# Expert sums by position: plain scatters and a VectorE addition in place of accumulating scatters

## The chip, the cores and the metric

The kernel runs on one core of one Trainium2 chip. The metric is the device time of one execution in microseconds (us). The kernel before takes 1779.52 us (median of 3 runs, 1778.25 to 1780.33).

## The reference, cut to what matters

An image (32 images of 196 patches) and a text (77 tokens) are turned into rows of 192 numbers, pass one attention layer with a feed-forward part, and then a mixture of experts. 273 tokens by a batch of 32 give the rows; padded, they are 23 steps of 384 rows = 8832 rows. The part around the change:

```python
s = scores + gate_b                       # 8 experts, 4 groups, 2 groups kept
_, idx = jax.lax.top_k(s, K)              # K = 2: a first and a second choice
w = jnp.take_along_axis(original_scores, idx, axis=1)
h = (x @ W1[e] + B1[e]) * (x @ W3[e] + B3[e])
expert_e = swiglu(h) @ W2[e] + B2[e]      # 192 -> 2 x 96 -> 96 -> 192
out[row] = row + shared_ffn(z) + w0 * expert_idx0(z) + w1 * expert_idx1(z)
```

Here z is the normalised row. The output of a row is thus a sum of three parts: the residual with the shared expert's output, the first choice's output, and the second choice's.

## The kernel before, in words

The kernel has three phases. The embedding phase makes the patch rows. The attention phase (`attention_phase`) is a software pipeline of 23 + 3 steps over 384 rows each. In step `i` the engines work on the front part (projections, scores) of rows `i`, the back part (attention output, feed-forward) of rows `i - 1`, the normalisation and shared expert (`ra`) of rows `i - 2`, and the choice of experts with the scatter (`rb`) of rows `i - 3`. Each engine's instructions stand in the order in which `step` of that engine issues them, and semaphores tie the engines together. The last steps have fewer parts, since no new rows come in: step 25, the last, has only the `rb` part.

In the `rb` part VectorE (DVE) ranks the scores (`choose_scores`, `choose_groups`, `choose_experts`), TensorE (PE) counts the rows per expert (`ranks`), and DVE turns the counts into two row numbers per token (`positions`, `idx`): its place in the list of its first expert, and its place in that of its second. GpSimd (POOL) then writes the row's payload (256 columns of z, the row's own number in column `IDX`, and two weights) to both places of the DRAM buffer `pay` by six indirect DMAs (`scatter`, L1189). Each expert's list is thus contiguous, and the two choices ("slots") lie in two halves. After the last step DVE makes a table of the lists (`table`), SP and ACT fill up each of the 16 lists by 128 padding rows (L757, L1160), and a barrier of all engines ends the phase. The residual rows with the shared expert's output (`hres`) are written by SP to the output (`out`, L742) when they are ready.

The expert phase (`expert_phase`) goes through 152 tiles of 128 list rows, as 76 pairs; the first 38 pairs are slot 0, the others slot 1. For a pair `q` SP loads two payload tiles (L1642) into a ring of 8 pairs; PE turns them (`e_turn`), ACT and DVE split them in parts (`e_high`, `e_low`), PE multiplies (`e_mains`, L1679 to L1683), ACT and DVE form the gated product (`e_product`, `e_gated`), PE turns it and multiplies again (`e_turn_g`, `e_second`), and ACT scales the result by the row's weight into `m_ys` (L1752). POOL then adds the tile to the rows of `out` by an indirect DMA with `compute_op=ALU.add` (L1766), two for a pair; the row numbers come from column `IDX` of the payload. A place of the ring is free again when these two have landed (`added`). Before the first scatter of slot 1, POOL waits for all of slot 0, since both add to the same rows.

In this phase the program order of DVE for a pair is: `e_product(q)` (L1794, L1796, L1797), `e_low(q + 2)` (L1785, L1786), `e_gated(q)` (L1801, L1805). That of ACT is: the copy for the product (L1732), the sigmoid (L1735), `e_high(q + 2)` (L1722), the copy of the turned gate (L1742), `m_ys` (L1752).

Of the kernel before, what the change touches and what calls it, by code (L numbers as in the profile page):

```python
# [7 lines left out]
F32 = mybir.dt.float32  # L8
# [35 lines left out]
IDX, WGT = 256, 257  # L44
# [498 lines left out]
def attention_phase(nc, block, T, hs, pay, out, pre, rt, places, head, embed):  # L543
# [25 lines left out]
    TAB_STEPS = 10  # L569
    rel_d = nc.dram_tensor("rel_d", (4 * TILES * SEQ * (PITCH - 1) + PITCH,), F32, kind="Internal").ap()  # L570
    with ExitStack() as ctx:
# [41 lines left out]
        gt8, ge8 = [sb(n, [128, TILES, EXPERTS, EXPERTS]) for n in ("gt8", "ge8")]  # L613
        pick = sb("pick", [128, TILES, NSLOT, EXPERTS], F32R)
# [30 lines left out]
        passed, last_in = pre.passed, sem("a_last_in")  # L645
        (c_in, hi_done, w_done, z_var, z_pow, z_nm_done, z_done, zt_done, zhi_done, zlo_done, main_done,
# [13 lines left out]
        out_rows = lambda s: out[bass.ds(s * ROWS, ROWS)].rearrange("(k p) d -> p k d", p=128)  # L660
# [15 lines left out]
        def _(sp):  # L676
# [13 lines left out]
            def step(i, u, front, back, nxt, ra, rb):  # L690
# [8 lines left out]
                if front:  # L699
# [14 lines left out]
                    for t in range(TILES):  # L714
# [28 lines left out]

            def load_experts(c):
# [9 lines left out]
            sp.wait_ge(tab_done, 1)  # L754
            for k in range(SE // 2):
# [5 lines left out]
            sp.wait_ge(pad_out, 16 * (SE + 1 + NSLOT))  # L761
# [259 lines left out]
        def _(act):  # L1021
# [135 lines left out]
            act.wait_ge(tab_done, 1)  # L1157
            for k in range(SE // 2, SE):
                row = act.value_load(places.pad_row[0:1, k:k + 1], min_val=0, max_val=NSLOT * SLOT_ROWS - 128)
                act.dma_start(pay[bass.ds(row, 128), :], T["pads"][128 * (k % EXPERTS):128 * (k % EXPERTS) + 128, :]).then_inc(  # L1160
                    pad_out, 16)

        @block.gpsimd
        def _(pool):
# [26 lines left out]

            def step(i, u, front, back, nxt, ra, rb):
# [751 lines left out]
```

## Time and profile before

| | |
|---|---|
| median of 3 runs | 1779.52 us |
| the profiled execution: its time | 1780.96 us |
| its span | 1779.2 us |
| span of attention steps, from one to the next | 52.65 us |
| expert phase: first payload load issued | 1459.8 us |
| expert phase: last scatter issued | 1770.4 us |
| POOL busy with the 152 accumulating scatters | 238.2 us |
| mean granted TensorE clock | 0.967 |

The profile is of one execution. All times in it count from the start of the span; the 1.8 us that the execution is longer than the span lie around it. "Busy" is time in which an engine executes; "idle before" is the time that it stood still ahead of an instruction, with what ended it behind the arrow. A DMA issue by POOL (DMA_INDIRECT) counts as busy POOL for the time that POOL makes its descriptors; the transfer itself goes on after that. SPq is SP's queue, where only issues are shown.

### The profile page before, as it was taken

To read this page: it belongs to the slowest core of one execution; us is meant where nothing else is said; L and a number is where in the kernel's file an instruction comes from. 1 tells how busy PE (TensorE), PEld (TensorE's weight loads), DVE (VectorE), ACT (ScalarE), POOL (GpSimd) and SP (SyncE) were. 2 spreads that over 40 slices of the span, in tenths; PEclk is the share of its full clock that TensorE was granted. 3 is DMA by queue.
4 is the path that set the end of the run, shared out by engine and by line. 5 is a ranking of instruction groups with operands and counts; after the bars stand their busy time and mean duration, and the time that the engine had idled before them with its cause. 6 is when DMAs were issued, how large, how long until landed. Compare 5 with 4: busy or idle time off the path is not lost. (4 is left out here: it accounts for less than half of the span.)

```text
span 1779.2 us, 35127 instructions
## 1 busy us (share of the span) xinstructions
PE 1638.7 (92%) x11974; PEld 1575.2 (89%) x11974; DVE 1246.3 (70%) x3751; ACT 937.2 (53%) x1912; POOL 679.1 (38%) x664
## 2 busy tenths in 40 slices
PE   8999899999999999999999999999998628888885
PEld 6999899999999999999999999999998528887874
DVE  6887466777777777777777777777777746565653
ACT  2445445555555555555565555555554415555553
POOL 1444121323333322233322233332223226787887
PEclk9999999999999999999999999999999759999998
DMA  7974322242222212222222222222223245777675
GB/s 272 304 234 161 89 51 53 60 137 78 69 63 72 67 48 76 75 63 70 68 52 67 78 68 64 71 64 49 78 68 100 78 118 106 117 125 123 115 119 71
DMA packets 201559, 170.99 MB, mean 96 GB/s; under 512 B 88606, under 2 KB 189192, under 8 KB 200968
## 3 DMA queue, kind: packets, MB, share of 16 engines
q1 hardware_dynamic: 163832, 126.12, 25.7%
q0 software_dynamic: 28512, 33.33, 10.7%
q10 hardware_dynamic: 9040, 9.29, 1.7%
q8 instruction: 99, 1.62, 0.4%
q14 instruction: 76, 0.62, 0.1%
HBM read 92.32 MB, written 70.52 MB: 92 GB/s over the span
## 5 line engine op out<-in xcount | busy, mean ns | idle before, releaser
L1766 POOL DMA_INDIRECT out<-m_ys,m_pl x152 | 238.2, 1567 | 85.3 <-issue 43.0
L1024 ACT ACTIVATE qk<-fr 128x384 f32<-128x384 f32 x276 | 135.1, 492 | 140.3 <-PE fr L816 140.2
L1189 POOL DMA_INDIRECT m_pay<-pz,idx x138 | 136.9, 992 | 141.6 <-issue 138.1
L1168 POOL TENSOR_TENSOR rstd<-ve,mhalf 128x3 f32<-128x3 f32 x46 | 41.3, 898 | 387.8 <-DVE ve L115 387.8
L868 PE MATMUL bk<-wo,o_hi 96*128 96x384 f32 x483 | 142.9, 359 | 0.0
L509 PE MATMUL acc<-wk,xb 128*128 128x194 f32 x784 | 140.0, 332 | 2.5 <-DMA xb<-in_xw 2.4
L855 PEld LDWEIGHTS bk<-bd,v 128*96 128x96 f32 x1104 | 128.9, 164 | 12.3 <-DVE bd L1272 6.3
L855 PE MATMUL bk<-bd,v 128*96 128x128 f32 x1104 | 133.4, 275 | 6.6 <-DVE bd L1272 6.0
L910 PE MATMUL bk<-lin,hT 128*128 128x192 f32 x828 | 138.4, 326 | 0.8 <-ACT hT L1028 0.8
L910 PEld LDWEIGHTS bk<-lin,hT 128*128 128x128 f32 x828 | 135.2, 190 | 1.1 <-ACT hT L1028 1.1
L1485 DVE SCALAR_TENSOR_TENSOR logit<-lg,pos 32x256 f32<-32x256 f32 x276 | 115.8, 419 | 25.1 <-PE lg L887 11.7
L509 PEld LDWEIGHTS acc<-wk,xb 128*128 128x128 f32 x784 | 127.8, 190 | 3.2 <-DMA xb<-in_xw 2.6
L867 PE MATMUL bk<-wo,o_lo 96*128 96x192 f32 x483 | 122.3, 253 | 0.0
L1474 DVE TENSOR_TENSOR o_lo<-bk,o_hi 96x512 fp32r<-96x512 f32 x138 | 94.4, 686 | 37.3 <-ACT o_hi L1028 33.4
L1028 ACT ACTIVATE hT<-bk,l1b 128x384 f32<-128x384 f32 x138 | 80.3, 582 | 74.5 <-PE bk L816 74.5
L1028 ACT ACTIVATE o_hi<-bk 96x512 fp32r<-96x512 f32 x138 | 81.9, 594 | 46.0 <-PE bk L855 46.0
L1024 ACT ACTIVATE v<-fr 128x384 f32<-128x384 f32 x138 | 67.3, 488 | 71.9 <-PE fr L816 71.9
L816 PE MATMUL fr<-s_hi,w_hi 128*128 128x384 f32 x276 | 96.3, 349 | 3.2 <-ACT qk L1024 2.2
L1653 PE MATMUL m_pm<-ident,m_pl 128*128 128x128 f32 x304 | 49.4, 287 | 52.6 <-DMA m_pl<-m_pay 52.4
L1653 PEld LDWEIGHTS m_pm<-ident,m_pl 128*128 128x128 f32 x304 | 37.7, 147 | 62.8 <-issue 29.5
L816 PE MATMUL fr<-s_tail,w_low 128*128 128x384 f32 x276 | 92.9, 336 | 0.0
L816 PE MATMUL fr<-s_lo,w_hi 128*128 128x384 f32 x276 | 92.7, 336 | 0.0
(315 smaller groups left out, 4866.4 us busy)
## 6 DMA issues: line engine op xcount, KB each, us to landing
xb<-in_xw SPq DMA_DIRECT2D x49, 512.0 KB, 4.9
m_pl<-m_pay SPq DMA_DIRECT2D x152, 130.0 KB, 2.5
rel_d<-relp SPq DMA_DIRECT2D x69, 252.0 KB
qk<-qk SPq DMA_DIRECT2D x276, 48.0 KB, 1.9
pos<-rel_d SPq DMA_DIRECT2D x69, 128.0 KB, 4.9
h<-hs SPq DMA_DIRECT2D x23, 288.0 KB, 3.7
hres<-hs SPq DMA_DIRECT2D x23, 288.0 KB, 3.1
out<-hres SPq DMA_DIRECT2D x23, 288.0 KB, 3.0
```

The costliest lines, as they stand in the source:

```text
L509: m = pe.matmul(acc[:, u, 0:D + 2], xb[:, u, k, :], wk[:, k, :], start=(k == 0), stop=(k == KC - 1))
L816: m = pe.matmul(out, a, b, start=(n == 0), stop=(n == 4))
L855: m = pe.matmul(bank[0:DQ, tile(q)], v[:, k // 2, DQ * hd:DQ * hd + DQ], bd[:, k // 2 * HEADS + hd, :], start=True, stop=True)
L867: pe.matmul(bank[:, 0:D], o_lo[:, t, hd, :], wo[:, hd, 0:D], start=False, stop=False)
L868: m = pe.matmul(bank[:, 0:2 * D], o_hi[:, t, hd, :], wo[:, hd, :], start=False, stop=(hd == HEADS - 1))
L910: m = pe.matmul(bank[:, 0:D], hT[:, c, tile(t)], lin2[:, c, :], start=(c == 0), stop=(c == DFF // 128 - 1))
L1024: act.activation(out, inp, func, **kw).then_inc(front_free, 1)
L1028: act.activation(out, inp, func, **kw).then_inc(back_free, 1)
L1189: pool.indirect_dma_start(pay[:, :], bass.IndirectOffsetOnAxis(ap=idx[:, t, slot:slot + 1], axis=0), pz[:, u, t, :], None).then_inc(scat, 16)
L1474: dve.tensor_tensor(o_lo[:, k // 2, h4, :], bk[0:DQ, bk_of("att", k), :].rearrange("p (h r) -> p h r", h=4), o_hi[:, k // 2, h4, :].bitcas ...
L1485: ins = dve.scalar_tensor_tensor(logit[p, t * HEADS:t * HEADS + HEADS, :], lg[p, t % 2, :].rearrange("p (h c) -> p h c", h=HEADS)[:, :, c: ...
L1766: pool.indirect_dma_start(out[:, :], bass.IndirectOffsetOnAxis(ap=pl[:, n % PL, IDX:IDX + 1].bitcast(U32), axis=0), ys[:, n % YS, :], None ...
```

## The change

All sums now travel by list position instead of meeting in `out`.

- The residual rows go to a DRAM buffer `resid` instead of `out`. In step `i` SP loads those of rows `i - 3` back, three tiles into buffers that are idle then (`row_loads`), and POOL writes them by three indirect DMAs to their first-choice places in a new DRAM buffer `sofar` (`row_scatter`). For the last two steps' rows `hres` itself is the source.
- DVE also stores the second-choice place in the payload (column `NEXT`).
- In the expert phase SP loads for each tile, besides the payload, the 192-wide rows of `sofar` at the same places (`load_sum`, 10 pairs behind the payload), DVE adds them to `m_ys` (`e_add`), and POOL writes the sum without an addition: in slot 0 to the second-choice places of `sofar`, in slot 1 to the rows of `out`.
- The first additions of slot 1 are put back in DVE's order (`HELD`, `turn`), since its loads of `sofar` wait until all of slot 0 has been written.
- The payload ring grows from 8 to 16 pairs, `m_ys` from 8 to 24 tiles; `put` takes the place of `added`.
- The padding rows of slot 0 are written from when their places are known (`tab_steps` 2) instead of when the table is done; those of slot 1 are written by SP within the expert phase. Each padding also goes to `sofar`.

```diff
@@ attention_phase, SP
-        out_rows = lambda s: out[bass.ds(s * ROWS, ROWS)].rearrange("(k p) d -> p k d", p=128)
+        out_rows = lambda s: resid[bass.ds(s * ROWS, ROWS)].rearrange("(k p) d -> p k d", p=128)
+                if 3 <= i <= STEPS:
+                    row_loads(i - 3, r)
+            def row_loads(s, r):
+                sp.wait_ge(out_st, 16 * s + 16)
+                sp.wait_ge(pick_done, s + 1)
+                for t in range(TILES):
+                    if t == 2:
+                        sp.wait_ge(g_done, r + 1)
+                    sp.dma_start(row_back[t], resid[s * ROWS + 128 * t:s * ROWS + 128 * t + 128, :]).then_inc(row_in, 16)
-            sp.wait_ge(tab_done, 1)
-            for k in range(SE // 2):
+            sp.wait_ge(tab_steps, 2)
+            for k in range(EXPERTS):
...
@@ ACT: step 4, the gate, the end
+                        act.dma_start(sofar[at:at + EXPERTS * 128, :], T["pads"][EXPERTS * 128:, 0:D]).then_inc(pad_out, 16)
+                    wait(act, row_out, 16 * TILES * (r - 1))
-            act.wait_ge(tab_done, 1)
-            for k in range(SE // 2, SE):
+            act.wait_ge(tab_steps, 2)
+            for k in range(EXPERTS):
...
+                act.dma_start(sofar[bass.ds(row, 128), :], T["pads"][128 * k:128 * k + 128, 0:D]).then_inc(pad_out, 16)
@@ POOL
+            def row_scatter(s, t):
+                if s < STEPS - 2:
+                    pool.wait_ge(row_in, 16 * TILES * (s + 1))
+                    rows = row_back[t]
+                else:
+                    pool.wait_ge(add_done, s + 1)
+                    rows = hres[:, s % 2, t, :]
+                pool.wait_ge(idx_done, s + 1)
+                pool.indirect_dma_start(sofar[:, :], bass.IndirectOffsetOnAxis(ap=idx[:, t, 0:1], axis=0), rows,
+                                        None).then_inc(row_out, 16)
@@ DVE
             def choose_experts(s, u):
+                wait(dve, row_out, 16 * TILES * s)
...
                 wait(dve, scat, s * 16 * NSLOT * TILES)
+                wait(dve, row_out, s * 16 * TILES)
+                dve.tensor_copy(pz[:, s % 2, :, NEXT].bitcast(U32), row[:, :, 1])
@@ expert_phase
-    RING, YS = 8, 8
+    RING, YS, RL, SEMS = 16, 24, 24, 4
+    AFTER, HELD = 10, 9
+            def load(q):
+                if q >= RING:
+                    sp.wait_ge(put[(q - RING) % SEMS], up_to(q - RING))
...
+            def load_sum(q):
+                if q == PAIRS:
+                    for k in range(SEMS):
+                        sp.wait_ge(put[k], 32 * len(range(k, PAIRS, SEMS)))
...
+                for n in (2 * q, 2 * q + 1):
+                    sp.dma_start(rl[:, n % RL, :], sofar[bass.ds(rows.pop(n), 128), :]).then_inc(rl_in[q % SEMS], 16)
+            for q in range(NP + AFTER):
+                if RING <= q < RING + EXPERTS:
+                    second_pads(q - RING)
+                if q == PAIRS:
+                    sp.wait_ge(pad_in, 32 * EXPERTS)
+                if q < NP:
+                    load(q)
+                if q >= AFTER:
+                    load_sum(q - AFTER)
@@ expert_phase, POOL
-                            ys[:, n % YS, :], None, compute_op=ALU.add).then_inc(added[(q - 3) % RING], 16)
+            for q in range(NP):
+                pool.wait_ge(e_sum, q + 1)
+                if q >= SEMS:
+                    pool.wait_ge(put[q % SEMS], up_to(q - SEMS))
+                for n in (2 * q, 2 * q + 1):
+                    there, at = (sofar, NEXT) if n < NT else (out, IDX)
+                    pool.indirect_dma_start(
+                        there[:, :], bass.IndirectOffsetOnAxis(ap=pl[:, n % PL, at:at + 1].bitcast(U32), axis=0),
+                        ys[:, n % YS, :], None).then_inc(put[q % SEMS], 16)
@@ expert_phase, DVE
+            def e_add(q):
+                dve.wait_ge(e_ys, q + 1)
+                dve.wait_ge(rl_in[q % SEMS], up_to(q))
+                there = slice(2 * q % YS, 2 * q % YS + 2)
+                dve.tensor_tensor(ys[:, there, :], ys[:, there, :], rl[:, 2 * q % RL:2 * q % RL + 2, :], ALU.add).then_inc(
+                    e_sum, 1)
+            turn = lambda q: q + 3 if q < PAIRS else max(q + 3, PAIRS + HELD + (q - PAIRS) // 2)
```

How the instructions stand. First DVE in the expert phase, one pair in the middle of slot 0, before:

```order
2880 L1794 TENSOR_TENSOR m_ep<-m_pm,m_ep 128x384 [waits m_h1_done,m_main_done]
2881 L1796 TENSOR_SCALAR m_ep<-m_ep 128x2x96 [waits m_e_prod]
2882 L1797 TENSOR_SCALAR m_ep<-m_ep 128x2x96
2883 L1785 TENSOR_TENSOR m_e_lo<-m_pm,m_e_hi 128x256 [waits m_zhi_done,m_dve_steps]
2884 L1786 TENSOR_TENSOR m_e_tail<-m_pm,m_e_hi 64x256
2885 L1801 SCALAR_TENSOR_TENSOR m_e<-m_ep 128x192 [waits m_xg_done]
2886 L1805 TENSOR_TENSOR m_eg<-m_e,m_es 128x192 [waits m_gt_done,m_sg_done,m_dve_steps]
2887 L1794 TENSOR_TENSOR m_ep<-m_pm,m_ep 128x384 [waits m_h1_done,m_main_done]
```

The same stretch of the changed kernel, where L1883 is `e_add`, `m_rl` the loaded rows of `sofar`, and L1866 what was L1794:

```order
2953 L1866 TENSOR_TENSOR m_ep<-m_pm,m_ep 128x384 [waits m_h1_done,m_main_done]
2954 L1868 TENSOR_SCALAR m_ep<-m_ep 128x2x96 [waits m_e_prod]
2955 L1869 TENSOR_SCALAR m_ep<-m_ep 128x2x96
2956 L1857 TENSOR_TENSOR m_e_lo<-m_pm,m_e_hi 128x256 [waits m_zhi_done,m_dve_steps]
2957 L1858 TENSOR_TENSOR m_e_tail<-m_pm,m_e_hi 64x256
2958 L1873 SCALAR_TENSOR_TENSOR m_e<-m_ep 128x192 [waits m_xg_done]
2959 L1877 TENSOR_TENSOR m_eg<-m_e,m_es 128x192 [waits m_gt_done,m_sg_done,m_dve_steps]
2960 L1883 TENSOR_TENSOR m_ys<-m_ys,m_rl 128x384 [waits m_rl_in1,m_e_ys]
2961 L1866 TENSOR_TENSOR m_ep<-m_pm,m_ep 128x384 [waits m_h1_done,m_main_done]
```

One instruction has come in, between the gated product of a pair and the product of the next.

Then POOL in the last two steps of the attention phase, before (L1189 is the payload scatter):

```order
419 L1207 TENSOR_SCALAR hT<-hT 128x3x96 [waits r_tok_done,r_xg_done]
420 L1189 DMA m_pay<-pz,idx 145408x260 [waits r_z_done,r_idx_done]
421 L1189 DMA m_pay<-pz,idx 145408x260 x5
422 L1189 DMA m_pay<-pz,idx 145408x260 [waits r_idx_done]
423 L1189 DMA m_pay<-pz,idx 145408x260 x5
```

The same place of the changed kernel, where L1205 is the payload scatter and L1217 the row scatter:

```order
482 L1235 TENSOR_SCALAR hT<-hT 128x3x96 [waits r_tok_done,r_xg_done]
483 L1205 DMA m_pay<-pz,idx 145408x260 [waits r_z_done,r_idx_done]
484 L1205 DMA m_pay<-pz,idx 145408x260 x5
485 L1217 DMA m_sofar<-hres,idx 147456x192 [waits r_idx_done,r_add_done] x3
486 L1205 DMA m_pay<-pz,idx 145408x260 [waits r_idx_done]
487 L1205 DMA m_pay<-pz,idx 145408x260 x5
488 L1217 DMA m_sofar<-hres,idx 147456x192 [waits r_idx_done,r_add_done] x3
```

Three row scatters now stand between the payload scatters of the last two steps, and three behind the last.

Last, DVE in the last step of the attention phase, the head of `choose_experts`, in the changed kernel:

```order
2659 L1426 TENSOR_TENSOR s8m<-s,cnt 128x24 [waits r_pick_steps]
2660 L1405 TENSOR_TENSOR gt<-s8m 128x192 [waits m_row_out,r_pick_steps]
2661 L1406 TENSOR_TENSOR ge<-s8m 128x192
2662 L1407 TENSOR_TENSOR ge<-ge,m_lt 128x192 [waits r_pick_steps]
2663 L1409 TENSOR_TENSOR gt<-gt,ge 128x192 [waits r_pick_steps]
2664 L1410 TENSOR_REDUCE cnt<-gt 128x24 [waits r_pick_steps]
2665 L1437 TENSOR_SCALAR pick<-cnt 128x3x8 [waits r_rank_done,r_pick_steps]
```

and before:

```order
2637 L1392 TENSOR_TENSOR s8m<-s,cnt 128x24 [waits r_pick_steps]
2638 L1371 TENSOR_TENSOR gt<-s8m 128x192 [waits r_pick_steps]
2639 L1372 TENSOR_TENSOR ge<-s8m 128x192
2640 L1373 TENSOR_TENSOR ge<-ge,m_lt 128x192 [waits r_pick_steps]
2641 L1375 TENSOR_TENSOR gt<-gt,ge 128x192 [waits r_pick_steps]
2642 L1376 TENSOR_REDUCE cnt<-gt 128x24 [waits r_pick_steps]
2643 L1402 TENSOR_SCALAR pick<-cnt 128x3x8 [waits r_rank_done,r_pick_steps]
```

The ranking has the added wait for `row_out`: the row scatters of the step before must have landed, since `gt` and `ge` hold the rows that they read in most steps.

## Rows read from the trace of the kernel before

**Rows 1.** Windows: busy PE, PEld, DVE, ACT, POOL, PEclk, DMA share, GB/s
```profile
600.00:1200.00 600.00, 597.09 (x4724) 581.13 (x4723) 448.43 (x1359) 342.49 (x674) 186.78 (x198) 1.00 0.25 66
1462.00:1756.00 294.00, 252.80 (x1507) 236.68 (x1508) 178.93 (x527) 166.20 (x448) 224.73 (x144) 0.96 0.70 117
```

**Rows 2.** Costliest groups of the page: busy, mean ns | idle before, releaser
```profile
L1766 POOL DMA_INDIRECT out<-m_ys,m_pl x152 | 238.2, 1567 | 85.3 <-issue 43.0
...
L1189 POOL DMA_INDIRECT m_pay<-pz,idx x138 | 136.9, 992 | 141.6 <-issue 138.1
```

**Rows 3.** DVE timeline, expert phase, product rows: start, us, what, idle before
```profile
1469.31 0.56 DVE L1794 TENSOR_TENSOR m_ep<-m_pm,m_ep 128x384 f32<-128x384 f32 x1 [3.27 <-ACT m_ep L1732]
...
1578.46 0.56 DVE L1794 TENSOR_TENSOR m_ep<-m_pm,m_ep 128x384 f32<-128x384 f32 x1 [0.37 <-ACT m_ep L1732]
...
1756.49 0.56 DVE L1794 TENSOR_TENSOR m_ep<-m_pm,m_ep 128x384 f32<-128x384 f32 x1 [1.82 <-ACT m_ep L1732]
```

**Rows 4.** Timeline of one pair in the expert phase, DVE only
```profile
1563.02 0.56 DVE L1794 TENSOR_TENSOR m_ep<-m_pm,m_ep 128x384 f32<-128x384 f32 x1 [1.00 <-ACT m_ep L1732]
...
1564.86 0.42 DVE L1785 TENSOR_TENSOR m_e_lo<-m_pm,m_e_hi 128x256 fp32r<-128x256 f32 x1 [0.82 <-ACT m_e_hi L1722]
...
1566.18 0.55 DVE L1794 TENSOR_TENSOR m_ep<-m_pm,m_ep 128x384 f32<-128x384 f32 x1
...
1574.86 0.54 DVE L1794 TENSOR_TENSOR m_ep<-m_pm,m_ep 128x384 f32<-128x384 f32 x1
```

**Rows 5.** Timeline, attention step: two DVE instructions of 384 columns in a row
```profile
714.12 0.56 DVE L1493 TENSOR_TENSOR x_lo<-bk,x_hi 128x384 fp32r<-128x384 f32 x1 [0.77 <-ACT x_low L1028]
714.59 0.54 DVE L1494 TENSOR_TENSOR x_tail<-bk,x_low 64x384 fp32r<-64x384 f32 x1
```

**Rows 6.** L1796 in the expert phase: ns min/median/max, first and last start
```profile
L1796 DVE TENSOR_SCALAR m_ep<-m_ep x76: 259/260/600, 1469.9 to 1757.1; 128x192 f32<-128x192 f32 x76
```

**Rows 7.** DMA queues, 1500 to 1740 us (124 tiles): packets, MB, share of 16 engines
```profile
q0 software_dynamic: 17816, 12.17, 47.5%
q1 hardware_dynamic: 17852, 16.51, 24.8%
```

**Rows 8.** DMA queues, 600 to 1200 us (72 payload scatters on q0)
```profile
q0 software_dynamic: 3408, 9.46, 4.4%
```

**Rows 9.** Timeline of the phase's end: ACT's last m_ys, POOL's last scatter
```profile
1761.72 0.73 ACT L1752 ACTIVATE m_ys<-m_pm,m_pl 128x192 f32<-128x192 f32 x2 [1.20 <-PE m_pm L1699]
...
1770.38 1.55 POOL L1766 DMA_INDIRECT out<-m_ys,m_pl  x1 [0.30 <-issue]
```

**Rows 10.** L1189: DMA from issue to landing
```profile
DMA to landing us min/median/max: 2.4/2.7/5.8
```

**Rows 11.** Timeline, last attention step and the start of the expert phase
```profile
1435.73 0.36 DVE L1371 TENSOR_TENSOR gt<-s8m 128x192 f32<-128x192 f32 x1
...
1436.72 0.96 POOL L1189 DMA_INDIRECT m_pay<-pz,idx  x1 [0.30 <-issue]
...
1440.54 0.17 DVE L1442 TENSOR_SCALAR t_nt<-t_cnt 128x16 f32<-128x16 f32 x1
...
1443.51 0.28 DVE L1460 CAST m_tab<-lg 4x128 int32<-4x128 f32 x1 [0.54 <-PE lg L1018]
...
1444.90 9.87 SPq L757 DMA_DIRECT2D m_pay<-in_pads  x8
...
1458.38 0.48 DVE L1777 MEMSET m_egT<- 1x512 f32 x1 [14.60 <-PEq L1822]
...
1459.77 1.98 SPq L1642 DMA_DIRECT2D m_pl<-m_pay  x4
```

**Rows 12.** Timeline of an attention step, POOL (idle before, releaser)
```profile
728.43 1.48 POOL L1221 TENSOR_TENSOR logit<-logit,sm 128x768 f32<-128x768 f32 x1 [2.28 <-DVE sm L1265]
...
737.97 0.86 POOL L1168 TENSOR_TENSOR z_rstd<-z_ve,mhalf 128x3 f32<-128x3 f32 x1 [6.86 <-DVE z_ve L115]
```

**Rows 13.** Timeline of an attention step, DVE: the ranking starts
```profile
747.29 0.34 DVE L1371 TENSOR_TENSOR gt<-s8m 128x192 f32<-128x192 f32 x1
```

More of the change, by code:

```diff
@@ L540, in embed_phase, with attention_phase @@
         return end
-def attention_phase(nc, block, T, hs, pay, out, pre, rt, places, head, embed):
+def attention_phase(nc, block, T, hs, pay, sofar, out, pre, rt, places, head, embed):
     SCALE = DQ ** -0.5
@@ L1156, in _ @@
             program(act, step)
[L1157 to L1161 removed]
+            act.wait_ge(tab_steps, 2)
+            for k in range(EXPERTS):
+                row = act.value_load(places.pad_row[0:1, k:k + 1], min_val=0, max_val=SLOT_ROWS - 128)
+                act.dma_start(sofar[bass.ds(row, 128), :], T["pads"][128 * k:128 * k + 128, 0:D]).then_inc(pad_out, 16)
         @block.gpsimd
@@ L1589, in _, with expert_phase @@
             program(dve, step, first)
-def expert_phase(nc, T, pay, out, places):
+def expert_phase(nc, T, pay, sofar, out, places):
     ALPHA, LIMIT = 1.702, 7.0
@@ L1619, in expert_phase @@
         egT = sb("m_egT", [97, 2, 2, 128])
-        ys = sb("m_ys", [128, YS, D])
+        ys, rl = sb("m_ys", [128, YS, D]), sb("m_rl", [128, RL, D])
         pm = ps("m_pm", [128, 8, 512])
@@ new lines, in second_pads @@
+            def second_pads(e):
+                row = sp.value_load(places.pad_row[0:1, EXPERTS + e:EXPERTS + e + 1], min_val=0,
+                                    max_val=NSLOT * SLOT_ROWS - 128)
+                sp.dma_start(pay[bass.ds(row, 128), :], T["pads"][128 * e:128 * e + 128, :]).then_inc(pad_in, 16)
+                sp.dma_start(sofar[bass.ds(row, 128), :], T["pads"][128 * e:128 * e + 128, 0:D]).then_inc(pad_in, 16)
+            for q in range(NP + AFTER):
[7 more added lines that the diff above has]
+                    load_sum(q - AFTER)
@@ L1747, in _ @@
                     if last >= 0:
-                        act.wait_ge(added[last % RING], 32 * (last // RING + 1))
+                        act.wait_ge(put[last % SEMS], up_to(last))
                     for t in range(2):
@@ L1805, in e_gated @@
                 dve.tensor_tensor(eg[:, q % 2, :, :], e1[:, q % 2, :, :], es[:, q % 2, :, :], ALU.mult).then_inc(g_done, 1)
+            def e_add(q):
[5 more added lines that the diff above has]
+            turn = lambda q: q + 3 if q < PAIRS else max(q + 3, PAIRS + HELD + (q - PAIRS) // 2)
             e_low(0)
             e_low(1)
-            for q in range(NP):
-                e_product(q)
-                if q + 2 < NP:
-                    e_low(q + 2)
-                e_gated(q)
+            for q in range(NP + 3):
+                if q < NP:
+                    e_product(q)
+                    if q + 2 < NP:
+                        e_low(q + 2)
+                    e_gated(q)
+                for k in range(max(q - HELD, 0), q):
+                    if turn(k) == q:
+                        e_add(k)
 def build(nc, T, out):
@@ L1828, in build @@
             embed = embed_phase(nc, block, T, hs, attention, head, places)
-            attention_phase(nc, block, T, hs, pay, out, attention, routing_weights(within, places.ident), places, head,
+            attention_phase(nc, block, T, hs, pay, sofar, out, attention, routing_weights(within, places.ident), places, head,
                             embed)
-        expert_phase(nc, T, pay, out, places)
+        expert_phase(nc, T, pay, sofar, out, places)
 def layouts(a):
```

67 lines of the change are left out of this document (40 added, 27 removed).

## Prediction

> **What bounds the kernel now.** I read the windows first. In the attention steps TensorE is busy 597.09 of 600 us at a granted clock of 1.00 [rows 1]: they are bound by PE, at 52.65 us a step, and whatever the change adds there costs nothing as long as PE does not wait for it. In the expert phase PE is busy 252.80 of 294 us and POOL 224.73 [rows 1]. Next, the groups: POOL's 152 accumulating scatters take 1567 ns each with about 0.30 us of issue between them [rows 2], which makes 3.7 us for a pair of tiles. DVE's product starts tell what a pair takes: from 1469.31 to 1756.49 there are 75 intervals [rows 3], so 287.2 / 75 = 3.83 us. Where nothing holds a pair back, it takes 3.16 us (1563.02 to 1566.18, no idle time ahead) or 3.60 us (1574.86 to 1578.46, with 0.37 idle) [rows 3, 4], in turns: 3.4 on average. So the expert phase is bound by POOL, through the ring of payload tiles, and behind it lies a loop of 3.4 us. At the end POOL is late: ACT's last `m_ys` is ready at 1762.45, the last scatter is issued from 1770.38 to 1771.93 [rows 9], and the span ends 7.3 us later, at 1779.2.
>
> **The change, part by part.**
>
> *The scatters on POOL.* No row shows a plain scatter of 192 columns. The nearest is the payload scatter, plain, 260 columns, 992 ns, 138 times; the accumulating one is the other bound, 1567 ns [rows 2]. I take 0.96 + 0.30 = 1.26 us, since the payload scatter differs only in width and in where its row numbers lie. A pair then costs POOL 2.5 us, below all that follows.
>
> *The addition on DVE.* The list of a pair on DVE is a closed loop: product, limit, wait for ACT (sigmoid, then `m_e_hi`: 0.82 us of idle ahead of L1785), two subtractions, two instructions of the gate, next product [rows 4]. ACT's part starts only behind the product, so the 0.82 us can't take up an instruction that stands at the loop's end. There stands `e_add`. Two 384-wide instructions start 0.47 us apart [rows 5]; both read PSUM, and `e_add` reads SBUF twice, so the bounds are 0.47 and the whole 0.56, and 0 if it fell wholly in idle time. I take 0.48. The 0.37 us ahead of some products [rows 3] is covered by it, but the loop without any idle time is still 3.16 to 3.23 (3.60 - 0.37), 3.22 with the few longer ones. New pair: 3.22 + 0.48 = 3.70 us. That is more than the 3.4 of the loop through PE, which thereby stops binding, and far more than POOL's 2.5.
>
> Of the 75 intervals, 3 at the start and 6 at the turn of the slots (additions held back) have no addition: 9 x 3.41 = 30.7. Six have two: 6 x 4.18 = 25.1. The other 60: 60 x 3.70 = 222.0. Sum 277.8 against 287.2: **-9.4 us**.
>
> *Rings and loads.* A payload load waits for `put` of 16 pairs before and is needed some 9 pairs later than that lands; a load of `sofar` is issued about 3.5 pairs (13 us) before its addition. SP's four payload issues at the start take 1.98 us [rows 11], so four per pair cost 2 us of 3.70; the eight paddings within the phase add two issues of some 1.2 us each (9.87 / 8) for 8 pairs, and use up 8 us of the 13. At the turn of slots the first sum load waits for pair 37's scatter, lands near step 42.5, and is used at step 47. Nothing there waits, by 1 us at the least. DMA: payload loads are 0.248 x 240 / 124 = 0.48 us of all 16 engines a tile, the accumulating scatters 0.475 x 240 / 124 = 0.92 [rows 7], plain payload scatters 0.044 x 600 / 72 = 0.37 [rows 8]. After: at most 2 x (0.48 + 0.48 + 0.37) = 2.66 of 3.70 us, 72%; before 2.8 of 3.83, 73%. So the transfers don't bind: the dropped accumulations pay for the added loads.
>
> *The end.* Behind the last `m_ys` there were 7.93 us up to the last scatter's first instant. Now there come `e_add` (0.6), the scatters of the last but one pair running out, and two scatters: counted from the last product start, `m_ys` of the last pair at +5.96, POOL's end at +9.8 against +15.4 (1771.93 - 1756.49). Landing from the scatter's end is 1.7 (2.7 - 0.96 [rows 10]) against about 2.1 at present. **-6.0 us**.
>
> *The turn between the phases.* POOL's payload scatters of step 24 end at 1437.68 [rows 11]. Now three row scatters follow, the last started at 1437.9 + 0.3 + 2 x 1.26 = 1440.7 and landed 2.7 us later [rows 10] at 1443.4. The ranking of step 25 started at 1435.73 [rows 11], and now waits for just that landing: 7.8 us later. The paddings no longer wait for the table (1443.79) but for L1442 (1440.71): +7.8 + 0.2 for the added copy gives 1448.7, so they start 4.9 us later than at present, and with them the barrier (1458.38) and the first load (1459.77). The other path, nine scatters on POOL from 1449.2, lands at 1449.2 + 8 x 1.26 + 2.7 = 1462.0, before the paddings' 1463.3. **+4.9 us**; bounds 3 (a landing after 2.4 us, shorter paddings) and 8 (a landing of 5.8 [rows 10]).
>
> *The attention steps.* The first row scatter (1.26) lies in the 2.28 us that POOL waits for `sm`; the other two (2.5) in the 6.86 us before `z_rstd` [rows 12]. They land some 3.5 us after 733, and the next ranking starts at 747.29 [rows 13]. SP's row loads go out while it waits. DVE gets one copy of 0.2 us. Nothing of it reaches PE, which is 99.5% busy [rows 1]. Two more big paddings in step 4: +0.6. Price 0.6; bounds 0 and 10 (0.5 us for 20 steps).
>
> **Sum.** 4.9 - 9.4 - 6.0 + 0.6 = -9.9 us. The profiled execution took 1780.96; 1771.1. It lies 1.44 us above the median of the runs, so against the median: **1769.6 us**.
>
> **A rule weighed.** L1796 takes 260 ns in the median and up to 600 beside the scatters [rows 6], and each such case lengthens the loop. The Trainium skill, "SBUF — State Buffer", section "Who interferes with whom", says that a VectorE instruction in a 2-port mode, as `tensor_scalar` can be, and GpSimd shut each other out; the trace agrees. It also says that one with two SBUF inputs, as `e_add` is, contends with what GpSimd reads. By that rule POOL could wait out each addition; POOL's pair would be 3.1 us and still below 3.70, so the sum stays.
>
> **The rivals.**
>
> 1. *The addition is hidden.* If DVE's loop had slack that I don't see, all pairs would take 3.41: 75 x 3.41 = 255.8, another 22.0 us less, 1747.6. For: 178.93 / 76 = 2.4 us of busy DVE per pair [rows 1] leave room. Against: the products of the short intervals start without idle time ahead. Chance 0.10.
> 2. *Slower: a plain scatter from these row numbers costs 1.57 us too.* Place: POOL in slot 1. The additions of slot 1 begin at the end of the tenth step of it, about 1649 (1474.2 + 9 x 3.41 + 39 x 3.70); POOL then has 76 scatters ahead: 76 x 1.855 = 141 us, to 1790, and 7.3 to the end: span 1797.5, against the median 1797.8. Held additions hurt only if POOL is slow: it decides above 1.35 us a scatter (76 x 1.35 = 103 us, up to where DVE ends). For: the row numbers lie in the payload as in the accumulating form. Against: 138 plain ones at 0.99. Chance 0.08.
> 3. *The loads come late.* SP's queue (paddings, waits in order), or sums that land after their turn, stall pairs at some places by 10 us in all, with a granted clock that, at 0.96 in the mean [rows 1], may drop further behind a stall: no gain, 1780. Against: the slack computed above. Chance 0.14.
> 4. *The attention steps grow* by 0.5 us each through the added traffic (0.25 DMA share at present [rows 1]): +10 us, 1779.6. Chance 0.08.
>
> **How the numbers follow.** The forecast has 0.60, with 1762 to 1777 as its own range: the pair by 0.05 us more or less (3.5 us), the turn by 3 us, the end by 2. For 8 in 10 the range has to take in most of rivals 3 and 4, not 1 and 2: 1757 to 1784. A difference below 0.2% (3.6 us) can't be told from none. Faster by more than that: nearly all of the forecast (0.58), rival 1 (0.10), a fifth of rivals 3 and 4 (0.05): 0.73. Same: 0.13. Slower: rival 2 and the worse part of 3: 0.14.
>
> **What would show it.** In the profile after: scatters of about 0.96 us; product starts 3.7 us apart in both slots, no idle time ahead of the product, and idle PE ahead of the gate's turn; `e_add` of 0.56 us without idle time before it but at the end; the ranking of step 25 waiting for a landing, and the first payload load near 1464.7; POOL idle before its last scatters; attention steps of 52.65. It is wrong if pairs take 3.4 or above 3.8, if the scatters take 1.5, or if PE waits for `m_pl`.

## The result and the profile after

The changed kernel takes 1792.25 us (median of 5, 1786.43 to 1793.22) against 1779.52 us: 1.0068 times as long, 95% interval 1.004 to 1.0096. Run again beside the kernel before, it gave 1.0057 (1.0036 to 1.0079). So it is slower by about 0.6%, 11 us, where 10 us less were forecast.

The groups of the page after. Columns: busy us, mean ns of one | idle before, releaser.

```profile
L1205 POOL DMA_INDIRECT m_pay<-pz,idx x138 | 136.8, 992 | 144.2 <-issue 137.2
L1838 POOL DMA_INDIRECT m_sofar<-m_ys,m_pl x76 | 72.9, 959 | 104.9 <-DVE m_ys L1883 93.3
L1838 POOL DMA_INDIRECT out<-m_ys,m_pl x76 | 74.5, 980 | 64.5 <-DVE m_ys L1883 47.8
```

The expert scatter fell from 1567 ns [rows 2] to 959 and 980, as forecast, and POOL now waits for DVE's addition: it binds no more. DVE in the expert phase shows what took its place (timeline of two pairs; start us, us, what [idle before]):

```profile
1601.27 0.55 DVE L1866 TENSOR_TENSOR m_ep<-m_pm,m_ep 128x384 f32<-128x384 f32 x1
1603.11 0.42 DVE L1857 TENSOR_TENSOR m_e_lo<-m_pm,m_e_hi 128x256 fp32r<-128x256 f32 x1 [0.82 <-ACT m_e_hi L1796]
...
1604.43 0.55 DVE L1883 TENSOR_TENSOR m_ys<-m_ys,m_rl 128x384 f32<-128x384 f32 x1
1604.90 0.55 DVE L1866 TENSOR_TENSOR m_ep<-m_pm,m_ep 128x384 f32<-128x384 f32 x1
1606.73 0.42 DVE L1857 TENSOR_TENSOR m_e_lo<-m_pm,m_e_hi 128x256 fp32r<-128x256 f32 x1 [0.82 <-ACT m_e_hi L1796]
```

Products start 3.63 us apart (1604.90 - 1601.27) without idle time ahead, and the 0.82 us ahead of the subtractions are still there. Over most of the phase this undisturbed pair takes 3.62 us. Three other places lost time.

*Step 4 of attention*, ACT's timeline (ACTq is its queue of DMA issues) and one line of the waits between 355 and 372 us:

```profile
355.62 0.69 ACTq L1093 DMA_DIRECT2D out<-in_pads  x1
356.35 2.30 ACTq L1096 DMA_DIRECT2D m_pay<-in_pads  x1
358.68 0.61 ACTq L1097 DMA_DIRECT2D m_sofar<-in_pads  x1
359.32 2.00 ACTq L1096 DMA_DIRECT2D m_pay<-in_pads  x1
361.36 1.91 ACTq L1097 DMA_DIRECT2D m_sofar<-in_pads  x1
363.37 1.25 ACT L1039 ACTIVATE qk<-fr 128x384 f32<-128x384 f32 x3 [6.80 <-issue]
```
```profile
PE fr L831 <- ACT qk L1039: 4.2, 1, 4.2
```

ACT's first `qk` stands behind five issues that take 7.6 us; PE waits 4.2 us for it.

*The turn between the phases*, answering to [rows 11]:

```profile
1443.29 0.96 POOL L1217 DMA_INDIRECT m_sofar<-hres,idx  x1 [0.30 <-issue]
...
1445.73 0.36 DVE L1405 TENSOR_TENSOR gt<-s8m 128x192 f32<-128x192 f32 x1 [7.27 <-DMA m_sofar<-hres,idx]
...
1453.58 0.28 DVE L1497 CAST m_tab<-lg 4x128 int32<-4x128 f32 x1 [0.54 <-PE lg L1033]
...
1461.35 0.96 POOL L1217 DMA_INDIRECT m_sofar<-hres,idx  x1 [0.30 <-issue]
...
1470.88 0.48 DVE L1849 MEMSET m_egT<- 1x512 f32 x1 [17.03 <-PEq L1908]
1472.25 0.93 SPq L1689 DMA_DIRECT2D m_pl<-m_pay  x2
```

The ranking waits 7.27 us for the row scatters, as forecast. But the barrier, which shows as the first instruction of DVE behind it, opens 9.5 us behind the start of POOL's last scatter (1470.88 - 1461.35), and SP's first payload load comes at 1472.25 instead of 1464.7.

*SP's queue* at the start of the phase, with its paddings, and at the turn of slots; behind it the group of the addition from 1476 us on (busy, mean ns | idle before, releasers):

```profile
1475.78 16.18 SPq L1689 DMA_DIRECT2D m_pl<-m_pay  x18
1492.14 0.85 SPq L1700 DMA_DIRECT2D m_rl<-m_sofar  x2
...
1513.45 0.55 SPq L1705 DMA_DIRECT2D m_pay<-in_pads  x1
1514.19 0.52 SPq L1706 DMA_DIRECT2D m_sofar<-in_pads  x1
...
1523.20 0.55 SPq L1705 DMA_DIRECT2D m_pay<-in_pads  x1
...
1656.67 0.85 SPq L1700 DMA_DIRECT2D m_rl<-m_sofar  x2
1667.66 0.86 SPq L1689 DMA_DIRECT2D m_pl<-m_pay  x2
```
```profile
L1883 DVE TENSOR_TENSOR m_ys<-m_ys,m_rl 128x384 f32<-128x384 f32 x76 | 41.6, 552 | 13.3 <-DMA m_rl<-m_sofar 9.9 <-ACT m_ys L1826 3.3
```

Eighteen payload loads take 16.18 us, 0.90 each; two turns of SP with paddings 9.75 (1513.45 to 1523.20), 4.9 each, against 3.62 for a pair. DVE waits 9.9 us for sums that have not landed. Product intervals 12 to 17 (counted from 1) are 4.66, 3.62, 6.62, 3.62, 5.44, 4.75. At the turn of slots SP stands from 1657.5 to 1667.66 ahead of one payload load, 8.5 us of it for the landing of a scatter to `out`.

**Where the time went**, in stages, each from the traces of all runs in which that stage is unedited. "Step 4" is from one softmax reciprocal (L1299) to the next; "turn" from the last of them to the first instruction behind the barrier.

| us | before | changed | difference | forecast |
|---|---|---|---|---|
| attention without step 4 | 1304.6 to 1305.9 (3 traces) | 1304.0 to 1306.5 (13) | 0 | 0 |
| step 4 | 52.8 to 54.0, mean 53.4 (3) | 58.4 to 61.4, mean 59.8 (9) | +6.4 | +0.6 |
| turn | 98.4, 99.6 | 107.3 to 109.4, mean 108.0 (7) | +9.0 | +4.9 |
| 75 product intervals | 287.2, 285.2 | 285.0 to 288.6, mean 286.8 (8) | +0.6 | -9.4 |
| last product to the end | 22.7 (2) | 18.0 (8) | -4.7 | -6.0 |
| sum | | | +11.3 | -9.9 |

+11.3 us is 0.63%; the two timings say 0.57 and 0.68%. From the barrier to the first product it takes 10.5 to 11.1 us in every trace. The first profile after shows only +5.4 us of span, since it fell on the shortest step 4 (58.4) and the shortest stalls, and the profile before on the longest of both: these places vary by 1 to 4 us from one execution to the next.

### The profile page after: what moved, and what is told of

Its sections match the earlier page's. It is cut to its first block and busy times, and to the rows that moved or that the text cites. A ratio compares the mean times of both kernels' runs of the same rounds, so it can differ in the third digit from the quotient of the medians.

```text
span 1784.6 us, 36261 instructions
## 1 busy us (share of the span) xinstructions
PE 1640.5 (92%) x11974; PEld 1573.2 (88%) x11974; DVE 1277.5 (72%) x3850; ACT 934.1 (52%) x1912; POOL 657.6 (37%) x733
## 5 line engine op out<-in xcount | busy, mean ns | idle before, releaser
L1205 POOL DMA_INDIRECT m_pay<-pz,idx x138 | 136.8, 992 | 144.2 <-issue 137.2
L1838 POOL DMA_INDIRECT m_sofar<-m_ys,m_pl x76 | 72.9, 959 | 104.9 <-DVE m_ys L1883 93.3
L1838 POOL DMA_INDIRECT out<-m_ys,m_pl x76 | 74.5, 980 | 64.5 <-DVE m_ys L1883 47.8
L831 PE MATMUL fr<-s_hi,w_lo 128*128 128x384 f32 x276 | 93.2, 338 | 0.0
```

The costliest lines, as they stand in the source:

```text
L831: m = pe.matmul(out, a, b, start=(n == 0), stop=(n == 4))
L1205: pool.indirect_dma_start(pay[:, :], bass.IndirectOffsetOnAxis(ap=idx[:, t, slot:slot + 1], axis=0), pz[:, u, t, :], None).then_inc(scat, 16)
L1838: pool.indirect_dma_start(there[:, :], bass.IndirectOffsetOnAxis(ap=pl[:, n % PL, at:at + 1].bitcast(U32), axis=0), ys[:, n % YS, :], None ...
```

## The experiments

Ratios are to the kernel before, run beside each, with their 95% intervals; the changed kernel's own are 1.0068 and 1.0057.

**1. The changed kernel again** (a_again, no edit).

> The changed kernel once more, unchanged. Its profiled execution so far (1786.4 us) was the fastest of five, 5.8 us below their median, so that a part of the loss may not be in that profile. Theory: a second profile shows a span near 1790 and the 4 to 6 us more stand at places where a transfer lands just in time (the stall of pairs 12 to 17, the turn of slots), with 3.62 us for an undisturbed pair as before. Rival: the difference is spread evenly over all attention steps (52.65 would become 52.9). Time: 1790 to 1793 for the median, ratio 1.006 to 1.008.

Measured: 1789.65 us, 1.0057 (1.0036 to 1.0079); span 1786.2. The time is just below the expected range, and the span grew by 1.6 us and not by 4 to 6. What grew stands where a transfer or an issue is late: step 4 took 59.65 us (58.41 in the first profile) and intervals 12 to 17 0.8 us more. The attention steps behind step 4 took 52.62 to 53.02, and the last 51.94, as in the first profile. The rival, an even spread, is out.

**2. Step 4** (pads_apart, pads_sp).

```diff
-  (i == 4, ACT)  act.dma_start(sofar[at:at + EXPERTS * 128, :], T["pads"][...])      # both slots
+  pads_apart:    if i in (6, 8): act.dma_start(sofar[...], T["pads"][...])             # one slot each
+  pads_sp:       if i == 3: sp.dma_start(sofar[...], T["pads"][...])                   # both, on SP
```

> The two spare paddings of m_sofar are issued in steps 6 and 8 instead of step 4. Theory (ACT stands still while its queue takes five big transfers in a row, 7.6 us, and PE then waits for m_qk): step 4 falls from 58.4 us to the 54.0 of the kernel before, steps 6 and 8 take 52.65 to 53.3, in all 3 to 4 us less than the changed kernel. Rival (each big padding costs PE about 1.2 us wherever it stands): step 4 54.0, steps 6 and 8 each 54 to 55, no gain.

> The changed kernel with the two spare paddings of m_sofar issued by SP, near the end of step 3, in a stretch in which SP stands idle, some 10 us ahead of the three that ACT issues. Theory (step 4 loses 6 us since ACT's own instructions stand behind the five issues on its queue): step 4 falls from 58.4 to 61.4 us to about 53.5, no other step grows by more than 0.5, 5 to 6 us less in all than the changed kernel, as where they were moved to steps 6 and 8. Rival (it is the 4.6 MB in the DMA engines that hold up the small transfers of m_qk): step 4 or the step before loses 3 us or more.

Measured: 1.0032 (1.0015 to 1.0048) and 1.0021 (1.0007 to 1.0035). Step 4 took 53.12 and 53.34, and no other step grew. ACT in pads_apart:

```profile
357.08 0.68 ACTq L1093 DMA_DIRECT2D out<-in_pads  x1
357.80 2.46 ACTq L1096 DMA_DIRECT2D m_pay<-in_pads  x1
360.29 0.73 ACTq L1096 DMA_DIRECT2D m_pay<-in_pads  x1
361.12 1.26 ACT L1039 ACTIVATE qk<-fr 128x384 f32<-128x384 f32 x3 [3.09 <-PE fr L831]
```

ACT is now ready before PE. The same bytes on SP, 10 us earlier, cost nothing: it is ACT's own instructions behind the issues, not the transfers. Shown: 6 us of the loss in step 4 (59.8 to 53.2); the median of pads_apart lies 3.8 us below that of a_again.

**3. The ranking's wait** (wait_less).

```diff
-                wait(dve, row_out, 16 * TILES * s)
+                wait(dve, row_out, 16 * TILES * (min(s, STEPS - 2) if isinstance(s, int) else s))
```

> Step 25's ranking no longer waits for the row scatters of step 24, which read another tile; the wait for them stays ahead of the write of the row numbers. Theory: the ranking starts near 1439 us instead of 1445.7, the row numbers (idx) are written near 1446 instead of 1451, as they now wait for the landing of those row scatters, and the first payload load comes about 5 us earlier, 1467; 5 us less in all. Rival (the delay lies in the row scatters and the barrier behind them, not in the ranking): less than 1.5 us gained.

Measured: 1.0034 (1.0018 to 1.0051). The turn took 103.36 us instead of 108.0, and `pz`/`idx` now do the waiting, behind a ranking that ran without it:

```profile
1441.20 0.36 DVE L1405 TENSOR_TENSOR gt<-s8m 128x192 f32<-128x192 f32 x1
...
1448.45 0.17 DVE L1459 CAST pz<-row 128x3 uint32<-128x3 f32 x1 [2.84 <-DMA m_sofar<-hres,idx]
```

Half of the turn's +9.0 hangs on this wait (4.6 us, 5 expected). Of the rest, 2.4 us stand between the end of DVE's table and the barrier (17.03 against 14.60).

**4. The barrier** (before_more, rows_first, rows_more, pads_tab). What stands between the last transfer and the first instruction behind the barrier?

```diff
   before_more (kernel before), last step, behind POOL's six payload scatters:
+                    for t in range(TILES): for slot in range(NSLOT):
+                        pool.indirect_dma_start(more[:, :], <idx[:, t, slot]>, pz[:, u, t, :], None)
   rows_first (changed kernel), last step: row_scatter(b, 0..2) ahead of scatter(b)
   rows_more (changed kernel), last step, behind row_scatter(b, 2):
+                    for t in range(TILES):
+                        pool.indirect_dma_start(more[:, :], <idx[:, t, 0]>, hres[:, b % 2, t, :], None)
   pads_tab (changed kernel), SP and ACT:
-            wait_ge(tab_steps, 2)
+            wait_ge(tab_done, 1)
```

> The kernel before, with six more plain scatters on POOL at the end of step 25, into a tensor of their own that nothing reads. In the kernel before the barrier between the phases opens at 1458.4 us, 3.4 us behind SP's last padding; POOL's last scatter starts at 1447.5. In the changed kernel it opens 9.5 us behind the start of POOL's last scatter, though its data had landed after 3.5. Theory (behind its last scatters POOL itself holds the barrier by some 9.4 us): the last scatter now starts near 1455.1, the barrier opens near 1464.5, and the kernel takes 6 us more. Rival (the barrier opens when paddings and scatters have landed; the 5 us of the changed kernel are of another cause): 1458.4, at most 1 us more. Expert phase unchanged by both, 287 us from the first to the last product.

> The changed kernel; in the last step alone POOL issues its three row scatters ahead of the six payload scatters, so that nine scatters stand in another order. So far the first instruction behind the barrier starts 9.53 us (to within 0.01 in seven traces) behind the start of POOL's last scatter, a row scatter, and 5.85 us behind a payload scatter in the kernel before with six more. Theory A (what POOL has to do at its end hangs on which kind of scatter is last): about 5.9 us, 3.5 us less in all. Theory B (it hangs on something else that the two programs differ in): 9.5 us again, no difference. In both the last scatter starts near 1461.4.

> The changed kernel with three more row scatters on POOL at the end of step 25, into a tensor that nothing reads. Theory A (the barrier opens a fixed 9.5 us behind POOL's last scatter): the last one starts 3.8 us later and the barrier opens 20.8 us behind the end of DVE's table instead of 17.0. Theory B (another engine's list sets it, and POOL's 9.5 us are only what is left beside it; in the kernel before with six more, POOL needed but 5.85): 17.0 to 17.2 us, no change in time.

> The changed kernel, whose last paddings on SP and ACT wait for the finished table, as in the kernel before, and so start 3.1 us later relative to it (they now start 2.0 us ahead of its end, then 1.1 behind). Theory A (POOL's list sets the barrier): SP's last padding then ends 12 us behind the table's end and lands at about 15, still ahead of 17.0: no change. Theory C (SP's or ACT's list, that is its paddings and what follows them, sets it): the barrier opens 20.1 us behind the table's end, 3 us more.

Measured: before_more 1.001 (0.9994 to 1.0027); the last scatter started at 1453.80 and the barrier opened at 1459.65, 5.85 behind it; from the end of DVE's table 2.5 us more than in the kernel before (17.14 against 14.60). The theory wanted 6 and the rival at most 1: neither fits. rows_first 1.0065 (1.0044 to 1.0085), 9.54 us (1463.33 to 1472.87). rows_more 1.0082 (1.0058 to 1.0106), and here the answer lies:

```profile
1467.05 0.96 POOL L1263 DMA_INDIRECT m_more<-hres,idx  x1 [0.30 <-issue]
```
```profile
1476.83 0.48 DVE L1854 MEMSET m_egT<- 1x512 f32 x1 [21.07 <-PEq L1913]
```

Three more scatters (3.8 us) put the barrier 4.04 us later (21.07 against 17.03) and 9.78 behind the last one. pads_tab, 1.0068 (1.0047 to 1.0088), moved SP's and ACT's paddings by 3.1 us against the table, and DVE waited 17.02: their lists do not set the barrier. One path is left by which the added scatters could act without POOL: SP waits for their landing too. But in pads_tab the transfers ran until 1468.0 at the latest and the barrier opened at 1471.64, within 4.6 us; in rows_more they ended by 1469.0 and it opened 7.8 us later, at 1476.83. So SP's wait is not it, and POOL's list is what remains: behind its last scatter of the changed kernel the barrier is held some 9.5 us, although the data have long landed (the DMA engines are idle from 1464.8 on). The kind of the last scatter is ruled out. The mechanism is not shown, nor why 5.85 us were enough in before_more.

**5. SP's queue** (spread, sp_lean).

```diff
   spread:
-                if RING <= q < RING + EXPERTS:
-                    second_pads(q - RING)
+                if RING <= q < RING + 2 * EXPERTS and q % 2 == 0:
+                    second_pads((q - RING) // 2)
   sp_lean:
+                if 6 <= q < 6 + 4 * EXPERTS and q % 4 == 2:
+                    second_pads((q - 6) // 4)
-                if q >= AFTER:
-                    load_sum(q - AFTER)
+                for k in range(max(q - AFTER, 0), min(q, NP)):
+                    if q == (k + EARLY if k < PAIRS else k + AFTER):
+                        load_sum(k)
-    AFTER, HELD = 10, 9
+    AFTER, EARLY, HELD = 10, 6, 7
```

> The eight paddings of slot 1 are issued in every second turn of SP's loop (turns 16 to 30) instead of in every turn from 16 to 23. Theory (SP's issues, 4.9 us for a turn with paddings against 3.6 us for a pair, eat the lead of the sum loads): the product intervals 12 to 17 go from 4.66 to 6.62 us back to 3.6 to 3.7, 6 to 7 us less in all, and no other interval grows by more than 0.3. Rival (the sum loads come late since the start of the phase gives them no lead, or the transfers themselves are the bound): a stall of 3 us or more stays in the first 20 pairs and the gain is below 3 us.

> The changed kernel with three distances of SP's and DVE's lists changed: the paddings of slot 1 go out every fourth turn of SP (6, 10, ... 34), the sum loads of slot 0 six turns behind the payload loads instead of ten (their additions are of value zero for the order of SP's slot 1), and the additions of slot 1 are held back by seven pairs instead of nine. Theory (a turn of SP takes 2.9 us without and 5.5 us with paddings, against 3.6 us for a pair; at the turn of slots SP stands 10 us at a payload load that waits for the held additions): the stalls at pairs 12 to 17 (7 to 8 us) and 50 to 53 (5 us) go, the 75 intervals sum to 272 to 276 us instead of 286, and 10 to 13 us less in all than the changed kernel, about as fast as the kernel before or slightly faster. Rival (the transfers themselves, 62 to 72% of the engines, land late): half of the stalls stay.

Measured: spread 1.0038 (1.0019 to 1.0057), sp_lean 0.999 (0.9978 to 1.0002). In spread the stall moved and shrank by less than half: intervals 16, 18, 20 and 22 are 5.05, 4.02, 5.52 and 4.78, 4.9 us above 3.62 in all, against 7 and 7.8 in the two profiles of the changed kernel. That is the rival's outcome; which of its two reasons holds, sp_lean shows below. SP's rows there say why: two turns, one with paddings, take 8.40 us (1523.12 to 1531.52), two pairs 7.24.

```profile
1523.12 0.87 SPq L1689 DMA_DIRECT2D m_pl<-m_pay  x2
1524.17 0.85 SPq L1700 DMA_DIRECT2D m_rl<-m_sofar  x2
1525.26 0.85 SPq L1689 DMA_DIRECT2D m_pl<-m_pay  x2
1526.29 1.60 SPq L1700 DMA_DIRECT2D m_rl<-m_sofar  x2
1528.66 0.54 SPq L1705 DMA_DIRECT2D m_pay<-in_pads  x1
1529.39 0.53 SPq L1706 DMA_DIRECT2D m_sofar<-in_pads  x1
```

With more lead and wider spacing, sp_lean has no interval over 3.7 between 11 and 23, and one of 5.74 at the turn of slots; 274.9 us for the 75, 12 less than the mean above. What DVE waits for sums there, between 1476 and 1740 us:

```profile
L1884 DVE TENSOR_TENSOR m_ys<-m_ys,m_rl x67: 549/551/559, 1496.3 to 1739.3; 128x384 f32<-128x384 f32 x67
its engine sat idle before it (us, times) until:
  DMA m_rl<-m_sofar: 1.4, 1
```

Shown: the order and spacing of SP's and DVE's lists, not the transfers, cost these 12 us, since the same transfers are still made. What each of the three distances is worth was not taken apart.

**6. DVE's loop and POOL's share** (add_mid, before_plain).

```diff
   add_mid:  e_product(q); e_add(k); e_low(q + 2); e_gated(q)     # was: product, low, gated, add
   before_plain (kernel before):
-                            ys[:, n % YS, :], None, compute_op=ALU.add)
+                            ys[:, n % YS, :], None)
```

> The changed kernel with the addition of a pair moved from the end of DVE's turn to between the product and the two subtractions, where DVE stands idle for 0.8 us. Theory (DVE's list is a closed loop, and 0.55 us at its end lengthen it by 0.46 while the gap could take them up): where nothing else holds a pair back (intervals 20 to 40 and from 58 on), it takes 3.4 us on average, alternating as in the kernel before, instead of 3.62; SP's issues then fall further behind, so stalls near pair 12 to 17 grow; in all 6 to 12 us less than the changed kernel. Rival (the loop is held by something else that the addition disturbs, such as PSUM or SBUF traffic, or by PE): the interval stays at 3.62.

> The kernel before, whose expert scatters write instead of adding; the addition of what is there is left out. It shows what the accumulation on POOL and the DMA engines costs by itself. Theory (POOL's 3.7 us bound the pair, behind it stands a loop of 3.4 us on PE and DVE): a scatter takes 0.96 us, product starts come 3.16 and 3.6 us apart in turns, 256 us instead of 287 for the 75 intervals, the tail behind the last product 5 us shorter; in all 34 to 36 us less, 1744 to 1747. Rival (PE and the loads bound as well): intervals of 3.6 or more, less than 18 us gained.

Measured: add_mid 0.9991 (0.9978 to 1.0003); before_plain 0.9773 (0.9756 to 0.979), 1740.87 us. before_plain leaves out the additions in `out`, so it is a measure and no kernel to use; it is 40 us faster, where 34 to 36 were expected. In it the 75 intervals sum to 256.3 us, 3.42 each (3.20 and 3.62 in turns): POOL's accumulation cost 31 us there and 6.7 at the end. In add_mid a pair takes 3.36 on average from interval 20 to 41, and the addition sits in what was idle time:

```profile
1600.81 0.56 DVE L1883 TENSOR_TENSOR m_ys<-m_ys,m_rl 128x384 f32<-128x384 f32 x1
1601.53 0.42 DVE L1857 TENSOR_TENSOR m_e_lo<-m_pm,m_e_hi 128x256 fp32r<-128x256 f32 x1 [0.15 <-ACT m_e_hi L1796]
```

So the addition costs 0.2 to 0.26 us a pair at the loop's end and nothing in its gap. The stalls stayed: intervals 12 to 19 take 36.3 us, 9.4 more than eight times 3.36.

**7. Together** (best1, best2, sums_first).

```diff
   best1 = pads_apart + wait_less + add_mid + sp_lean with HELD = 8
   best2 = best1, second_pads(e) on ACT, every third pair from the fourth on
   sums_first = best1, HELD = 7; in slot 1 a turn's load_sum stands ahead of its load
```

> Four edits at once: spare paddings of m_sofar in steps 6 and 8, the ranking of step 25 without its wait, the addition of a pair between product and subtractions, and the lists of SP and DVE of the run sp_lean (additions of slot 1 held back by eight pairs). If the four causes are independent: 5 to 6 us of step 4, 2 to 4 of the turn between phases, 12 of the stalls and 14 to 17 of the pairs (3.37 instead of 3.62 us for 60 of them) come off 1790: 1750 to 1757 us. Rival (SP, which needs 2.9 us a pair and 2.7 for each of eight pairs of paddings, against 3.37 now, falls behind again): stalls of 4 us or more stay between pairs 10 and 35, 1758 to 1765.

> As best1, but the paddings of slot 1 are issued by ACT, every third pair from the fourth on, instead of by SP. Theory (SP's queue is the scarce one): no stall between pairs 10 and 35 but for 1 us in each of the eight pairs in which ACT issues, 0 to 5 us less than best1. Rival (ACT's issues stand in the path of a pair, which goes through ACT four times, each costing 1.5 to 2 us): 8 x 1.5 = 12 us, slower than best1.

> As best1, but in slot 1 SP issues a turn's sum loads ahead of its payload loads, and the additions are held back by seven pairs instead of eight. Theory (the stall of intervals 49 and 50, 6.87 and 5.91 us, comes from sum loads that stand behind payload loads, which wait for scatters of the held additions): the two fall to 4.2 or less each, 3 to 5 us less than best1, 1752 to 1754. Rival (the loads of the sums cannot start before the last scatter of slot 0 has landed, and seven pairs are too few for them): the stall moves to intervals 44 to 48 and the time is that of best1 within 1 us.

Measured: best1 1756.58 us, 0.9863 (0.984 to 0.9887); best2 1758.93, 0.9876 (0.9856 to 0.9896); sums_first 1752.15, **0.9843 (0.9818 to 0.9869)**, 1.6% faster than the kernel before. best1 lies at the upper end of the range that was expected if the causes add up. Each pair of paddings on ACT costs 0.4 to 1.3 us in best2, where best1 has two stalls of 1.1 us ahead of the turn of slots: no gain. In sums_first the two long intervals fell from 6.87 and 5.91 to 5.55 and 5.16, not to 4.2, and stand one pair earlier; the 75 intervals fell from 262.5 to 259.1. Theory and rival both had a part, and the intervals of the two ratios overlap: the step from best1 to sums_first rests on one trace of each.

## Why the prediction was wrong

*Right:* the scatter at 0.96 us; that POOL bound the phase and a loop of 3.4 us lay behind it (255.8 was computed for 75 pairs without POOL and addition, before_plain has 256.3); that the addition lengthens DVE's closed loop (3.70 forecast, 3.62 measured: the loop without any idle time is 3.16, not 3.22); pairs with two additions (4.18, measured 4.22); that the ranking of step 25 waits for a landing; the attention steps untouched but for step 4.

*Wrong, in order of size:*

1. **"Nothing there waits, by 1 us at the least"**, with "four per pair cost 2 us of 3.70": 10 us, since the expert phase gained nothing instead of 9.4. The stalls themselves cost more: with 3.62 for its 3.70 the prediction's own sum gives 273.0 us for the 75 intervals (sp_lean, nearly without stalls, has 274.9), and 286.8 were measured. That 4.8 of these 13.8 us were made up by a pair priced too high is luck. The four first issues (1.98 us) were taken for the price of an issue; with the row numbers read for every fourth tile it is 0.90 at the start and 2.8 us for a whole turn (two turns in 5.62, 1493.17 to 1498.79). The first sum load was issued 19.9 us behind the first payload load, where 22 loads at that price make 11, and 3.5 us ahead of its addition (1492.14, 1495.64) instead of 13. The paddings were to use up 8 us of the lead; by the prediction's own terms (4.4 us a turn against 3.70) it would be 6, and at 4.9 against 3.62 it is 10. A row of the kernel before (SP's timeline) would have told it, 0.79 us a load:

```profile
1459.77 12.71 SPq L1642 DMA_DIRECT2D m_pl<-m_pay  x16
```

   And at the turn of slots the held additions hold SP itself, at the payload load that waits for their scatters. Rival 3 named this mechanism and its size of 10 us; it got 0.14.
2. **"Two more big paddings in step 4: +0.6"**: they cost 6.4. The step was priced from what three issues cost in the kernel before, where their 4.9 us end before PE has the first `fr` ready, so that ACT still waits for PE. That cover was used up, and what comes beyond it counts. ACT in the kernel before:

```profile
360.52 0.62 ACTq L1081 DMA_DIRECT2D m_pay<-in_pads  x1
361.24 1.26 ACT L1024 ACTIVATE qk<-fr 128x384 f32<-128x384 f32 x3 [4.07 <-PE fr L816]
```

3. **The turn, +4.9, measured +9.0.** Up to the end of DVE's table it grew by 6.6 us, where 8.0 were forecast. From there to the barrier it grew by 2.4 (17.03 against 14.60), where the earlier start of the paddings was to take off 3.1. The failing step is "nine scatters on POOL from 1449.2" that land "at 1462.0", before the paddings' 1463.3: the landing was taken as the moment at which POOL lets go. The barrier opens 9.5 us behind the last start. In the kernel before, POOL's last scatter starts 10.9 us ahead of the barrier, and the barrier opens within 1.4 us of the last transfer (the DMA engines are all but idle from 1457.0, it opens at 1458.38): there the paddings set it, and nothing in that trace showed POOL's part.
4. **The end, -6.0, measured -4.7.** DVE adds four pairs within 5 us there, and POOL runs eight scatters one after the other from 1769.24; the step had "two scatters" and what was running. The last one starts 11.5 us behind the last product (1778.15 - 1766.63) instead of 8.8. What follows it was shorter than forecast: 6.45 us to the end of the span, 8.8 in the kernel before.

```profile
1769.24 1.02 POOL L1838 DMA_INDIRECT out<-m_ys,m_pl  x1 [0.57 <-DVE m_ys L1883]
...
1778.15 0.96 POOL L1838 DMA_INDIRECT out<-m_ys,m_pl  x1 [0.30 <-DMA out<-m_ys,m_pl]
```

None of the four has to do with the rule that the prediction weighed. The Trainium skill, "SBUF — State Buffer", "Who interferes with whom", says that a VectorE instruction with two SBUF inputs contends with what GpSimd reads, and this case's trace agrees, where it can be seen:

```profile
1665.22 1.02 DVE L1883 TENSOR_TENSOR m_ys<-m_ys,m_rl 128x384 f32<-128x384 f32 x2
1665.74 1.33 POOL L1838 DMA_INDIRECT out<-m_ys,m_pl  x1 [0.31 <-issue]
```

Of the 152 expert scatters of the changed kernel 7 start while an addition runs; they take 1.12 us on average and up to 1.33, the others 0.96. The additions are not longer there (552 ns). In all this is 1.2 us on POOL, which does not bind, so the sum stays as the prediction said.

## What to carry to other kernels

Before loads are added to a queue, price a whole turn of that queue from its longest run of issues, register reads included, and compare it with the period of the loop that it feeds; then check what every waiting load holds back behind it. Work for an engine in a closed loop belongs in the gap where it waits, not at the end of its list. A big transfer issued by an engine that also computes costs that engine's time: issue it where it stands idle anyway, one at a time.

## What the runs showed of the hardware

- The same scatter of 192 columns on POOL costs 1567 ns accumulating and 964 ns writing (before, before_plain).
- A scatter that starts while DVE runs an addition of two SBUF tiles takes 1.12 us on average, up to 1.33, instead of 0.96 (7 of 152 in the changed kernel, 9 of 152 at 1.13 in add_mid); the addition keeps its 0.55.
- ACT's issues of DRAM-to-DRAM transfers of 0.8 to 1.5 MB took 0.6 to 0.9 us for some and 1.7 to 3.5 us for others, one behind the other.
- The barrier opened 9.53 or 9.54 us behind the start of POOL's last scatter in all 13 traces of the changed kernel and its variants with nine scatters in the last step, and 9.78 behind it with twelve, although the data land within 4. In before_more it opened after 5.85. What sets it is open.
- A padding pair on SP (one register read, two issues of 0.5 us) costs 2.1 us of its queue in the changed kernel (4.9 against 2.8 for a turn) and 2.8 in spread (8.40 for two turns, one with paddings).
